# A two-layer gated cross-attention and feed-forward stack: the loop over batch rows replaced by one plan over four resident groups

**Profile.** The page is one execution under the profiler, slowest core; times in us unless marked ns, Lnnn a source line. Parts: engine busy times, 40 slices in busy tenths (PEclk is TensorE's granted clock), DMA queues, the critical chain, the costliest instruction groups (busy, mean ns, idle before and its releaser), DMA issues.

```text
span 421.9 us, 5435 instructions
## 1 busy us (share of the span) xinstructions
PE 349.7 (83%) x1984; PEld 293.3 (70%) x1984; DVE 244.8 (58%) x533; ACT 156.9 (37%) x366; POOL 154.0 (37%) x140
## 2 busy tenths in 40 slices
PE   0678938799997797988789987889997797988993
PEld 0546726589886686776668966779886676767893
DVE  3963565424763728686865587523653738675643
ACT  1146523364324323532257342524224323533340
POOL 2213523457553513232422333335333513232332
PEclk9986665759999988998999999869999998999999
DMA  8601300102500000000010000010000000000101
GB/s 273 234 1 38 113 0 26 25 25 51 169 2 1 0 2 0 2 0 1 2 50 2 2 0 1 2 50 2 0 2 0 0 2 0 2 0 2 50 2 50
DMA packets 8934, 12.46 MB, mean 30 GB/s; under 512 B 792, under 2 KB 5759, under 8 KB 8908
## 3 DMA queue, kind: packets, MB, share of 16 engines
q1 hardware_dynamic: 8188, 11.06, 8.0%
q10 hardware_dynamic: 720, 1.05, 0.8%
HBM read 10.01 MB, written 2.10 MB: 29 GB/s over the span
## 4 chain that ended last, share of the span: by engine, by line
PE 55%; DVE 28%; ACT 6%; issue 4%; POOL 2%; DVEq 2%; DMA 1%; POOLq 0%; SPq 0%
PE ffn_acc L894 16%; PE up L894 15%; PE side L894 14%; DVE xn L723 6%; PE att_acc L894 4%; PE side L933 4%; DVE st L707 3%; DVE hid L875 2%; DVE T_l L730 2%; DVE x L855 2%; POOL rstd L460 2%; DVE hid L877 2%; DVE x L885 2%; ACT T_h L528 1%; DVE mv L710 1%
## 5 line engine op out<-in xcount | busy, mean ns | idle before, releaser
L495 POOL TENSOR_TENSOR hid_l<-hid,hid_h 128x512 fp32r<-128x512 f32 x64 | 83.0, 1297 | 153.5 <-ACT hid_h L618 91.8
L933 PE MATMUL side<-small,xn 128*128 128x128 f32 x128 | 23.2, 323 | 29.2 <-DVE xn L723 29.1
L605 ACT ACTIVATE hid<-up,small 128x512 f32<-128x512 f32 x32 | 22.0, 688 | 60.6 <-PE up L894 60.5
L618 ACT ACTIVATE hid_h<-hid 128x512 fp32r<-128x512 f32 x32 | 20.2, 632 | 59.5 <-DVE hid L877 59.5
L933 PEld LDWEIGHTS side<-small,xn 128*128 128x128 f32 x128 | 17.1, 164 | 36.0 <-issue 28.5
L894 PE MATMUL ffn_acc<-w_h,hid_h 128*128 128x256 f32 x128 | 38.5, 301 | 1.7 <-DVE x L885 1.5
L894 PE MATMUL ffn_acc<-wo_h,hid_h 128*128 128x256 f32 x128 | 37.2, 291 | 1.4 <-POOL hid_l L495 1.4
L894 PE MATMUL ffn_acc<-w_l,hid_h 128*128 128x256 f32 x128 | 37.4, 292 | 0.0
L894 PE MATMUL ffn_acc<-w_h,hid_l 128*128 128x256 f32 x128 | 37.3, 291 | 0.0
L875 DVE TENSOR_SCALAR hid<-up,small 128x512 f32<-128x512 f32 x32 | 23.9, 747 | 22.1 <-PE up L894 21.8
L894 PE MATMUL ffn_acc<-wo_l,hid_h 128*128 128x256 f32 x128 | 36.6, 286 | 0.0
(11 more groups left out here) (179 smaller groups left out, 956.3 us busy)
## 6 DMA issues: line engine op xcount, KB each, us to landing
r<-in_pieces SPq DMA_DIRECT2D x10, 256.0 KB, 2.6
x_raw<-in_x SPq DMA_DIRECT2D x4, 512.0 KB, 4.4
out_x<-x SPq DMA_DIRECT2D x4, 512.0 KB, 2.9
hid<-in_pieces SPq DMA_DIRECT2D x6, 256.0 KB, 5.5
x<-in_lora_b ACTq DMA_DIRECT2D x1, 512.0 KB, 6.7
rope_q<-in_rope_q SPq DMA_DIRECT2D x1, 384.0 KB, 7.3
mask<-in_mask SPq DMA_DIRECT2D x1, 308.0 KB
x<-in_wq SPq DMA_DIRECT2D x1, 256.0 KB, 6.9
```

The lines of the kernel that those rows point to most:

```text
L495: nc.gpsimd.tensor_tensor(hid_l[:, s, :], hid[:, s, :], hid_h[:, s, :].bitcast(F32), ALU.subtract).then_inc(hid_lo.sem, 1)
L605: nc.scalar.activation(hid[:, s, :], up[c % 2][:, :], ACT.Gelu, bias=small[:, C_B1 + c:C_B1 + c + 1]).then_inc(act_ok.sem, 1)
L618: nc.scalar.activation(hid_h[:, s, :], hid[:, s, :], ACT.Copy).then_inc(hid_hi1.sem, 1)
L933: last = nc.tensor.transpose(banks[c][:, t * P:(t + 1) * P], xn[:, t, c * P:(c + 1) * P], ident)
```

**Timings so far.**

- time, median of 3 (lowest, highest): 423.65 us (421.06, 424.15)
- span of the profiled execution: 421.9 us, 5435 instructions
- the profiled execution's own time: not given apart from its span
- PE busy: 349.7 us, 83%, 1984 matmuls
- DVE busy: 244.8 us, 58%
- ACT busy: 156.9 us, 37%
- POOL busy: 154.0 us, 37%
- chain that ended last: PE 55%, DVE 28%, ACT 6%, issue 4%, POOL 2%, DVE's queue 2%, DMA 1%

**Task.**

```python
# x: (2, 1024, 256) f32, ctx: (2, 77, 256), FF width 1024, 4 heads of 64
x = x + tanh(g_xattn[0]) * L0_xattn(layernorm(x), ctx, mask)    # rmsnorm, rope, 4 query heads on 1 kv head, softmax over 77
x = x + tanh(g_ffn[0]) * (gelu(layernorm(x) @ w1 + b1) @ w2 + b2)
# L1_xattn: qp, kp, vp = relu(proj + bias); relu(relu(qp @ kp.T) / 16 + mask) @ vp)
x = x + tanh(g_xattn[1]) * L1_xattn(layernorm(x), ctx, ctx, mask)
# L1_ffn: for each of the two picked experts k, with low-rank A_k, B_k of rank 16:
#   top_k_values[k] * (relu(h @ wi.T + (h @ A_k.T) @ B_k.T) @ wo.T), h = layernorm(x)
x = x + tanh(g_ffn[1]) * L1_ffn(layernorm(x))
```

**Patch.** The hardware loop over batch rows goes (it ran its body once), and `x` holds all four groups in place. All 32 layer-0 chunks come first, then all 32 layer-1 chunks. The second row's first attention thus lies beside the layer-0 chunks. Three transposed sets are handed round by `set_of`, and the transposed probabilities have tiles of their own. PSUM's attention banks become side banks: a ring of 4, and a ring of all 8 until the first up product. The attention sums `pv` and `out` take side banks too. Of the four tiles of a norm DVE makes the even ones, ACT the odd ones (there are two `xn` buffers). The scaling of `wq0`, `wkv0` and `kv` moves from DVE to ACT, the low part of `wq0` and the rotation of k to POOL. ACT's exponentials and DVE's reciprocals have plan entries of their own. The first group's norm and residual go by halves, results are stored by halves, and the order of loads is new. Before the first up product the plan now has group 0's attention, and group 1's up to the second pair of logits; the LoRA preparation moves behind it.

```diff
-A, B = 0, 1
+GROUPS = BATCH * SEQ // GROUP
+SETS = 3
+def set_of(layer, g):
+    return (g if layer == 0 else GROUPS + g) % SETS
...
+START = [
+    ("stats", 0, 0, 0), ("stats", 0, 0, 1), ("wq0",), ("norm", 0, 0, 0), ("norm", 0, 0, 1), ("ctx_stats",), ("lnT", 0, 0), ("wkv0",),
+    ("stats", 0, 1, WHOLE), ("q", 0), ("norm", 0, 1, WHOLE), ("kv", 0), ("rope", 0), ("lnT", 0, 1), ("kvT", 0), ("qT", 0), ("q", 1),
+    ("lg", 0, 0), ("lg", 0, 1), ("exp", 0, 0), ("lg", 0, 2), ("exp", 0, 1), ("lg", 0, 3), ("rope", 1), ("soft", 0, 0), ("exp", 0, 2),
+    ("soft", 0, 1), ("vo", 0), ("exp", 0, 3), ("pT", 0, 0), ("pT", 0, 1), ("soft", 0, 2), ("pv", 0, 0), ("pv", 0, 1), ("gates",), ("soft", 0, 3), ("res0", 0, 0),
+    ("qT", 1), ("pT", 0, 2), ("pT", 0, 3), ("stats", 1, 0, 0), ("pv", 0, 2), ("pv", 0, 3), ("piece", 0), ("res0", 0, 1),
+    ("lg", 1, 0), ("piece", 1), ("lg", 1, 1), ("stats", 1, 0, 1), ("norm", 1, 0, 0), ("norm", 1, 0, 1), ("exp", 1, 0), ("piece", 2), ("exp", 1, 1), ("lg", 1, 2), ("lg", 1, 3),
+    ("piece", 3), ("lnT", 1, 0), ("soft", 1, 0), ("soft", 1, 1),
+]
...
+    chunks = [(l, g, c) for l in range(2) for g in range(GROUPS) for c in range(FCH)]
...
+def at(unit, part=0):
+    return 3 * unit + part
 BESIDE = [
...
+    (attention0(2),
+     [at(2), at(3), at(4), at(5), at(5, 1), at(7), at(8), at(8), at(8, 1), at(9), at(9), at(9, 1), at(9, 1), at(9, 2), at(10), at(10, 1), at(11), at(11),
+      at(11, 1), at(11, 2), at(11, 2), at(12), at(12), at(12), at(12, 1), at(13), at(13), at(13, 1), at(13, 2), at(14), at(15, 2)]),
...
+    (attention1(0), [at(14), at(15), at(17), at(18), at(20), at(21), at(22), at(22, 1), at(23), at(24), at(26), at(27)]),
...
+    (attention1(3), [at(38), at(39), at(41), at(42), at(44), at(45), at(46), at(46, 1), at(47), at(48), at(50), at(51)]),
...
+SIDE_BANKS, ALL_BANKS = 4, 8
...
-        x = sb("x", [P, 2, TILES, D])
-        xn = sb("xn", [P, TILES, D])
-        x_raw = sb("x_raw", [P, 2, TILES, D])
+        x = sb("x", [P, GROUPS, TILES, D])
+        xn = [sb(f"xn{n}", [P, TILES, D]) for n in range(2)]
+        T_h = [sb(f"T_h{n}", [P, DCH, GROUP], F32R) for n in range(SETS)]
+        pT_h, pT_l = sb("pT_h", [PCH, 2, 3, P], F32R), sb("pT_l", [PCH, 2, 3, P], F32R)
...
+                elif kind == "norm":   # scalar engine
+                    for t in halves[b]:
+                        if t % 2:
+                            nc.scalar.activation(rows_of(l, g)[:, t, :], x[:, g, t, :], ACT.Identity, bias=shift[:, n, t:t + 1],
+                                                 scale=rstd[:, n, t:t + 1]).then_inc(xn_act.sem, 1)
...
+                elif kind == "norm":   # vector engine
+                    dve.wait_ge(rstd_ok.sem, rstd_ok.at(*key))
+                    v.scalar_tensor_tensor(shift[:, n, cols], mv[:, n, cols, 0], -1.0, rstd[:, n, cols], ALU.mult, ALU.mult).then_inc(shift_ok.sem, 1)
+                    for t in ts:
+                        if t % 2 == 0:
+                            v.tensor_scalar(rows_of(l, g)[:, t, :], x[:, g, t, :], mv[:, n, t, 0:1], rstd[:, n, t:t + 1], ALU.subtract,
+                                            ALU.mult).then_inc(xn_dve.sem, 1)
...
-            with eng.Fori(0, BATCH - 1) as i:
-                for s, ahead in BODY:
-                    stage(i + ahead, *s)
+            for s in PLAN:
+                stage(*s)
```

More of the change, by code:

```diff
@@ L69, in attention1 @@
 def attention1(g):
[L71 to L84, removed]
@@ L89 @@
+PIECES_FIRST = 4
 LAG = (2, 3)
 def feed_forward():
-    up, delta, high = [], [], []
+    chunks = [(l, g, c) for l in range(2) for g in range(GROUPS) for c in range(FCH)]
     down = {}
[L98 to L104, removed]
@@ L105, in feed_forward @@
-    slots = []
[L106 to L109, removed]
-    return slots
+    for n, (l, g, c) in enumerate(chunks):
+        down[n + LAG[l]] = [("down", l, g, c)] + ([("resf", l, g)] if c == FCH - 1 else [])
+    slots = []
+    for n in range(max(down) + 1):
+        back = [("delta1",) + chunks[n - 1][1:]] if 1 <= n <= len(chunks) and chunks[n - 1][0] else []
+        if n < len(chunks) and chunks[n][0] == 0 and chunks[n][2] in (2, 4):
+            back.append(("bias", chunks[n][1], chunks[n][2] // 2 - 1))
+        slots.append(back)
+        slots.append([("base1" if chunks[n][0] else "up0",) + chunks[n][1:]] if n < len(chunks) else [])
+        high = [("high0",) + chunks[n][1:]] if n < len(chunks) and chunks[n][0] == 0 else []
+        slots.append(down.get(n, []) + high)
@@ L120 @@
 ]
 FF_SLOTS = feed_forward()
[L124 to L139, removed]
-    return order
@@ L144 @@
[L144 to L152, removed]
@@ L154, with plan @@
-BODY = plan(LOOP_FROM, ROW_SLOTS, 0) + [(s, ahead + 1) for s, ahead in plan(0, LOOP_FROM, 1)]
-END = plan(LOOP_FROM, len(FF_SLOTS), BATCH - 1)
-PLAN = [s for s, _ in START if s[0] not in ("weights", "context_weights", "query_weights", "picks", "lora", "piece")] + [s for s, _ in END]
+def plan():
+    order = list(START)
+    for n, slot in enumerate(FF_SLOTS):
+        for stages, places in BESIDE:
+            order += [s for s, place in zip(stages, places, strict=True) if place == n]
+        order += slot
+    return order
@@ L161 @@
+PLAN = plan()
+assert len(PLAN) == len(set(PLAN))
+assert all(place < len(FF_SLOTS) for _, places in BESIDE for place in places)
 TILES_OF = {
@@ L166, with side_tiles, back @@
     "pT": lambda g, t: [("pT", g, t)],
+    "pv": lambda g, t: [] if t % 2 else [("pv", g, t // 2)],
     "qp": lambda g: [("qp", g, c) for c in range(DCH)],
     "sc": lambda g: [("sc", g)],
+    "out": lambda g: [("out", g, b) for b in range(2)],
     "u": lambda g: [("u", g)],
[L170 to L174, removed]
-}
-SIDE = [t for s in PLAN if s[0] in TILES_OF for t in TILES_OF[s[0]](*s[1:])]
-assert len(SIDE) % 2 == 0
-CHUNKS = [(l, g, c) for l in range(2) for g in (A, B) for c in range(FCH)]
+    "kv": lambda r: [("kv", r)],
+    "kvT": lambda r: [("kvT", r)],
+    "vo": lambda r: [("vo", r, 0), ("vo", r, 1)],
+    "kp": lambda r: [("kp", r)],
+    "vp": lambda r: [("vp", r)],
+    "lora_a": lambda: [("la",)],
+    "lora_b": lambda n: [("lb", n, 0), ("lb", n, 1)],
+}
+SIDE_BANKS, ALL_BANKS = 4, 8
+def side_tiles():
+    bank, held, n = {}, {}, 0
+    first = PLAN.index(("up0", 0, 0))
+    before_of = {}
+    for k, s in enumerate(PLAN):
+        for tile in TILES_OF[s[0]](*s[1:]) if s[0] in TILES_OF else []:
+            if k > first and n >= 0:
+                n = -SIDE_BANKS * 1000
+            b = n % (ALL_BANKS if k < first else SIDE_BANKS)
+            n += 1
+            bank[tile], before_of[tile] = b, held.get(b)
+            held[b] = tile
+        if k == first:
+            early = dict(held)
+    return bank, before_of, early
+SIDE_BANK, SIDE_BEFORE, SIDE_EARLY = side_tiles()
+SIDE = list(SIDE_BANK)
+CHUNKS = [(l, g, c) for l in range(2) for g in range(GROUPS) for c in range(FCH)]
+NUMBER = {k: n for n, k in enumerate(CHUNKS)}
+def back(k, distance):
+    return CHUNKS[NUMBER[k] - distance] if NUMBER[k] >= distance else None
 class Signal:
@@ L290, in gated_flamingo @@
-        in_outw, in_lora, in_mask1 = sem("in_outw"), sem("in_lora"), sem("in_mask1")
+        banks = side + up + ffn_acc
+        UP_BANK, ACC_BANK = SIDE_BANKS, SIDE_BANKS + 2
+        in_small, in_rope, in_wq0, in_wkv, in_rope_k = sem("in_small"), sem("in_rope"), sem("in_wq0"), sem("in_wkv"), sem("in_rope_k")
+        in_ctx, in_ctxw, in_outw, in_mask1, in_b2 = sem("in_ctx"), sem("in_ctxw"), sem("in_outw"), sem("in_mask1"), sem("in_b2")
+        in_lora_b, in_lora_a, in_topk = sem("in_lora_b"), sem("in_lora_a"), sem("in_topk")
@@ L301, in stages @@
-        def stages(kind):
-            return [s for s in PLAN if s[0] == kind]
-        norms = [s[1:] for s in stages("norm")]
-        lnT = [(l, g, c) for l, g in norms for c in range(DCH)]
-        order_g = {k: [s[1] for s in stages(k)] for k in ("q", "qT", "res0", "qp", "sc", "out", "res1", "u")}
-        side_full = signal("side_full", SIDE)
-        acc_full = signal("acc_full", [key for s in PLAN for key in ([(s[0], s[1], s[2] // 2)] if s[0] == "pv" and s[2] % 2 else
-                                                              [("out", s[1], b) for b in range(2)] if s[0] == "out" else [])])
@@ new lines, in gated_flamingo, with stages, keys @@
+        gate_ok, bk_ok, gb2_ok = sem("gate_ok"), sem("bk_ok"), sem("gb2_ok")
+        pick_step, pick_ok, lora_hi, lora_lo = sem("pick_step"), sem("pick_ok"), sem("lora_hi"), sem("lora_lo")
+        memset_ok = sem("memset_ok")
+        def stages(*kinds):
+            return [s for s in PLAN if s[0] in kinds]
+        def keys(kind, *tails):
+            return [s[1:] + tail for s in stages(kind) for tail in (tails or [()])]
+        side_full = signal("side_full", [tile for s in PLAN if s[0] not in ("pv", "up0", "base1") and s[0] in TILES_OF for tile in TILES_OF[s[0]](*s[1:])] )
@@ new lines, in gated_flamingo @@
```

(169 more changed lines are left out.)

885 lines of the change are left out of this document (438 added, 447 removed).

**Effect.** New time over old: 0.922, so faster.

The changed kernel took 389.89 us (median of 4, 387.12 to 390.76) against 422.36 us before in the same comparison (419.04 to 424.15): a ratio of 0.922, interval 0.915 to 0.929. That is about 33 us less, where the terms of the forecast added up to 63. The time lies 0.1 us inside the upper bound of the forecast range (390), and two of its four executions lie above that bound.

What follows compares the result with a forecast made beforehand. The prediction took PE to bound the kernel, by its feeding and its clock, not its columns. From 423.65 us it took 23 (start), 9 (clock), 30 (waits) and 1 (last chunks and stores): 361 us, between 340 and 390.

Steps and rivals of the forecast that it cites:

- The start: Before the first up product: a shorter first chain brings it from 69.33 to about 51 us, 23 us less.
- The clock: From 30 to 100 us, granted at 0.70 and 0.67: a denser stream brings back about half of 17 us, 9 less.
- The waits in the stream: PE's waits among the chunks: 4 side banks, 3 sets and norms made several chunks ahead give 30 us less.
- The way to slower: Whole stream: short gaps everywhere keep the clock near 0.70 to the end, 440 us with the start's idle; slower had chance 0.04.

**Why the prediction was right on the direction and the range, and missed half of the size.**

**Main cause.** Most of the gain, 21 of 33 us, comes once the stream of chunks is running, and it is there because the side stages get room. With all layer-0 chunks first, a group's second attention can start long before its first layer-1 chunk (in the changed plan 18 chunks ahead, spread over 13), and the first attentions of groups 2 and 3 are spread over about 14 chunks. A row-by-row order leaves at most about 6 chunks between a group's layer-0 residual and its first layer-1 chunk. Shown by two kernels that kept the new order of chunks: the second attentions moved back to within 5 to 6 chunks of their use cost 22 us (411.8 us against 389.9), and the first attentions of groups 2 and 3 pressed into 8 chunks too brought it to 432.8 us, 2.7% above the kernel before. With the chunks in row order, the side stages at about their earlier slots and the rest as changed, the kernel took 429.7 us, 1.1% above it. The early lead is in these kernels too (about 11 us in the row-order one, which ends behind the kernel before all the same). So with all side stages pressed together, the changed kernel's stream is slower than that of the kernel before. Why was not found: the slots of these kernels are those of the kernel before or near them, not tuned for the new stages. For second attentions the room comes from the order of chunks. For the first attentions of groups 2 and 3 a row-by-row order might give it as well; that wasn't tried.

**The start: 23 us forecast from a shorter first chain, next to nothing of it measured as such.** This is the step that failed. The forecast took the first up product from 69 us to 51, with 5 us of other matmuls already done, and counted another 9 us for the higher clock. The product came at 62.0 us. Counted by work done (each matmul with its time at the higher clock, some 297 us in all), PE had 40 us of work behind it at 85.9 us instead of 97.9, a lead of 12 us, where the two terms had 32. Up to that point PE idled for 31.5 us, where the kernel before had idled for 30.3, and was busy for 54.4 us instead of 67.6. Up to the first up product it idled for 26.5 us instead of 27.3, and made 206 matmuls in 35.5 busy us at a granted clock of 0.89, where there had been 177 in 42.1 us at 0.78. PE thus waits as long before the stream as it did; the whole lead is busy time that got shorter, the clock's part first of all. The plan puts two more stages of group 1 ahead of the first up product, and lets their logits sit in the banks that the up products need; the trace shows one wait of 5.2 us for an exponential there. What the new start is worth alone, or without that wait, wasn't tried.

**The clock: right as a mechanism and about right in size (9 us forecast), but not only early.** From 30 to 100 us the granted clock went from 0.70 and 0.67 to 0.87 and 0.89. Busy time times the missing share of the clock falls there from 17.5 to 6.4 us, which makes 11 us as an estimate. Over the whole kernel the mean rose from 0.914 to 0.956, worth about 16 us of PE's busy time. The forecast priced later waits by their idle time alone. In the kernel with late second attentions PE idled 12.5 us more and was also busy 12.5 us longer, at a mean of 0.933. That isn't a fixed price: without the table loads PE idled 9.4 us less and was busy only 1.0 us less, at 0.954.

**The waits in the stream: 30 us forecast, about 21 measured, and only half of that as waits.** The lead grows from 12 us at 40 us of work to 33 us at 280. From 40 us of work to the end of the profiled executions PE's idle time fell by 14.5 us (41.8 to 27.4) and its busy time by 10.2 us (282.2 to 272.0). The waits for norms fell from 29.1 us in 15 to 9.6 us in one long one, as forecast. But of the 29.1 us, the 9.6 us of the first wait are for the input and were not to be had, and 17.4 us with these lay before 100 us, in the stretch of the start's term. In the stream they were 11.7 us, and all of them went. Against that stand new waits of PE, 8.9 us in 10, for ACT's Relu of layer 1, which the kernel before had none of.

**What the prediction did not see: activation tables.** It said only that ACT takes on more in the same stretch. In the kernel before, the second row's softmax lay mostly beside layer-1 chunks, whose Relu caused no load, and there were 8 table loads. In the changed kernel it lies beside layer-0 chunks, whose Gelu does, and there are 16, each 1.28 us, 12 of them between 100 and 200 us. Six of these lie between 105 and 121 us, in the stretch where the early lead shrinks from 12 to about 8 us. With one table for both functions the kernel took 376.6 us, 13 us less. That is the price of all 15 loads that went; what the 8 new ones cost alone wasn't measured. The Trainium skill ("ScalarE: Activation LUTs", section "What ACT_TABLE_LOAD costs") gives ~1283 ns for a load and ~2.66 us in total for a switch, with a drain of ~1380 ns. The rows of this case agree on the load (1283 ns the mean) and show no such drain: the activation behind a load starts 0.01 to 0.02 us after it where its operand is ready. The Trainium skill's rule (the same page, section "Table sets: the hidden batching unit") is to batch activations by set. The new order gives that up for layer 0, and the kernel without 15 of the loads shows what they cost here, 13 us.

**What had no part: the shared norms.** The forecast let the norms on two engines shorten the first chain. With all of them on DVE the first up product came at 61.3 us, not later than with both, and the kernel took 385.9 us, no slower; DVE's busy time rose from 215.4 to 229.4 us, and ACT, which holds the exponentials, the Gelu and the table loads, was relieved by 15 us.

**The deeper side ring** is worth 9 us in the kernel in row order (438.6 us with 2 banks, 429.7 with 4). There it came mostly as busy time of PE (7.4 us more, with 2.6 us more idle). In the changed kernel the ring can't be made shorter alone: the logits that run ahead of their exponentials need it.

**The way to slower** that was named, short gaps that keep the clock near 0.70 up to 440 us, did not come. The kernel with both kinds of attention pressed together goes some way there: PE was busy for 348.0 us at a mean clock of 0.917 instead of 326.4 us at 0.956.

**The total.** The measured 389.89 us lies inside the stated 340 to 390 us by 0.1 us, with about half of the forecast gain. That it fell inside the range is luck; the direction is not.

**What to carry to other kernels.**

When one engine's work is a chain of stages through the others, fix the order of the bulk work so that each stage can stand several bulk units before its user, and then do spread it: the same order of chunks was worth 33 us with the stages spread and nothing with them pressed together. Split a forecast for TensorE into idle time and busy time, and read both from the trace afterwards: an earlier first product was here no sign of less idling. Price a wait of TensorE as a range that starts at its idle time, since the busy time beside it grew by as much again in one kernel here and hardly at all in another. Before two functions of ScalarE are laid side by side, count the table loads: this plan doubled them to 16, and without 15 of them it was 13 us faster.

**What was unexpected of the hardware.**

A wait of TensorE has no fixed price. Moving four attentions later added 12.5 us of idle time and 12.5 us of busy time for the same 1984 matmuls, with the mean granted clock falling from 0.956 to 0.933. A side ring of 2 banks in place of 4 (in row order) added 2.6 us of idle and 7.4 us of busy time, from 0.916 to 0.899. Taking out the table loads took away 9.4 us of idle and 1.0 us of busy time, at a clock that stayed (0.956 and 0.954). And those 15 table loads, 19 us of an engine that is busy for under half of the span, were worth 13 us of the kernel's time.
